# Perceiver kernel: experts in fp32 tiles of 64 slots in column halves, top-k scores in row halves, transposes and context products in other places

## The chip, the cores and the metric

The kernel runs on one core of one Trainium2 chip, as one launch. The metric is the device time in microseconds. The kernel before was run three times.

## The reference

512 tokens of 512 features pass through six blocks, each added to its input: cross attention of 16 heads on a context of 8192 x 384, an attention by distributions, a ternary feed-forward, a block with top-k cross attention, FiLM and a state space filter, causal attention, and experts. Two of them matter here.

Top-k cross attention (4 heads of 32, 8192 keys). For every token and head the 32 highest scores are kept, and their softmax, averaged over the heads, weighs the context:

```
scores = jnp.where(vision_mask[:, None, None, :], scores, -jnp.inf)
topv, topi = jax.lax.top_k(scores, K_TOP)
probs = jax.nn.softmax(topv, axis=-1)
attn = jnp.zeros_like(scores).at[bi, hi, ti, topi].set(probs)
attn_mean = attn.mean(axis=1)
V = x_vision @ Wv
c_t = jnp.einsum('btg,bgd->btd', attn_mean, V)
```

Experts (32 experts, 512 to 1024 to 512, top 1) beside a shared expert of the same size:

```
shared_out = _swiglu(x, shared_gate_w, shared_up_w, shared_down_w)
logits = x @ gate_w
topk_ids = jnp.argmax(logits, axis=-1)
scores = jax.nn.sigmoid(topk_val)[:, None]
xs = x * scores
g = _grouped_mm(sorted_x, routed_gate_w, tokens_per_expert)
u = _grouped_mm(sorted_x, routed_up_w, tokens_per_expert)
d = _grouped_mm(jax.nn.silu(g) * u, routed_down_w, tokens_per_expert)
```

On the drawn inputs the routing gives 239 tokens to one expert, 141 to another, between 1 and 31 to 16 others, and none to the remaining 14.

## The kernel before

The phases run one after another with a barrier between them; each engine has its own program written out by hand, and semaphores join them. Queues of the DMAs are SP's, and GpSimd's for the stores of the keys.

**Top-k, `topk_projections` and `topk_context`.** Keys of two heads share 64 rows in DRAM, with the mask as row 65 (`AUG`). The queries `qz` are stored per head with zeros in the other head's rows, so that one matmul over 65 rows gives one head's scores (line 1509). Tokens come in 4 tiles of 128 (`tt`), each with 4 heads (`h`), and the 8192 keys in 8 blocks of 1024 (`g`). For each head VectorE takes the maxima of each 256 scores (`candidates`, line 1651), picks the 32nd largest from them (`select`, lines 1657 to 1675), and masks the exponentials that ScalarE has written to PSUM (`mask`, line 1711); GpSimd adds the heads to `acc` (line 1639). While one head is masked, TensorE computes the scores of the next (`scores`) and ScalarE copies them out (line 1566). When the next head is the first of a tile, `acc` is also turned, 128 columns at a time (`turn`, line 1520), copied to `accT` (line 1571), and multiplied with the context (`times_context`, line 1529), 16 context blocks a tile. Before, the turn of block g - 2 stands behind the scores of block g, and a context block stands behind every second score block of every head, those of the first head included.

**Experts, `experts`.** Routing puts tokens on slots; an expert with n tokens gets the ceiling of n / 128 tiles, and a tile works with one expert's weights, 3 x 2 MB in fp32, of which there are two sets in SBUF. The number of tiles is a register (`n2`, tiles in pairs). Every weight is split into a high and a low bf16 part: ScalarE rounds (`high`, line 2506), VectorE subtracts for gate and up (`low`, line 2609), GpSimd for down (line 2667). A product is three bf16 matmuls per chunk (`TERMS`). Each tile on TensorE: gate products (`up`, line 2441), `spread` of the tile before (line 2452), up products, `gather` of the next tile (line 2432), transposes of the hidden values (line 2472), down products (line 2480). `spread` is added to X on VectorE each tile. SP loads the next weights when their parts are made (`w_low`). The shared expert (lines 2414 and 2420) stands between the routing and this loop and takes the second set of weights.

```
for half in range(2):
    for c in range(DC):
        for a, w in TERMS:
            ins = pe.matmul(ps[:, 2 * m + half, :], xep[:, a, c, :],
                            wp[m][:, w, c, half * 512:(half + 1) * 512],
                            start=(c == 0 and a + w == 0), stop=(c == DC - 1 and a == 1))
```

Two other lines of the kernel have shapes that the change uses, both in `causal_attention`: line 2104 takes 64 rows of the array for each of two heads, line 2129 writes 64 output partitions for each of two heads. Line 2107 adds the causal mask over the whole array.

## Time and profile before

| | us |
|---|---|
| median of 3 runs | 4121.19 |
| lowest, highest | 4117.82, 4132.44 |
| profiled execution | 4130.45 |
| its span, first to last instruction | 4128.8 |

In the profiled execution TensorE is busy for 3319.5 us (80%), VectorE 2791.7 (68%), ScalarE 2102.0 (51%), GpSimd 413.7 (10%), at a mean granted TensorE clock of 0.909 of full speed. Busy shares are means over very different phases: the heads of the first cross attention take from about 330 to 1900 us, the top-k stage from 2257 to 2967, the experts the time from 3487 to the end. A stage's own rows say what sets its pace. An fp32 matmul is two instructions in the trace. In the rows, PE is TensorE, PEld its weight loads, DVE VectorE, ACT ScalarE, POOL GpSimd, and xN counts instructions merged in one row.

### The profile page before, as it was taken

Reading aid. Unit: us, or ns where it says so; the run is one execution under the profiler, and the core shown is the slowest. Engines: PE = TensorE matmul, PEld = TensorE weight load, DVE = VectorE, ACT = ScalarE, POOL = GpSimd, SP = SyncE. Lnnn points to the kernel's source line nnn. Section 1 sums busy time; section 2 is a strip of 40 time slices with the busy share of each in tenths; the row PEclk is TensorE's granted clock in tenths of the full one; section 3 lists DMA queues with packets and bytes.
Section 4 is the critical chain, followed back from the end, with each engine's and each line's share of the span. In section 5 each row is a group of like instructions: output and inputs, shape, how many; then the busy total and the mean of one; then the engine's idle time right before and its main releaser. Section 6 shows DMA issues by size and latency. Waiting matters only on the chain. (4 is left out here: it accounts for less than half of the span.)

```text
span 4128.8 us, 68727 instructions
## 1 busy us (share of the span) xinstructions
PE 3319.5 (80%) x24243; PEld 1925.2 (47%) x24544; DVE 2791.7 (68%) x3813; ACT 2102.0 (51%) x2591; POOL 413.7 (10%) x162
## 2 busy tenths in 40 slices
PE   0477989898989898999436878778698697988887
PEld 0464656565656565655222433434343344444443
DVE  8927787878797978785371667667241334288988
ACT  5416676767676767674322454555201023165655
POOL 0000000000000000000001133243100000033332
PEclk9968999999999999999667878888899898999999
DMA  3414040404040403130205434345512201186765
GB/s 129 145 80 154 24 132 16 145 7 142 7 141 15 132 26 121 42 105 23 94 18 181 149 116 142 119 128 152 203 41 94 95 1 64 61 326 249 258 244 213
DMA packets 140362, 468.22 MB, mean 113 GB/s; under 512 B 15563, under 2 KB 36555, under 8 KB 134507
## 3 DMA queue, kind: packets, MB, share of 16 engines
q1 hardware_dynamic: 138862, 461.83, 33.4%
q0 software_dynamic: 1344, 4.26, 0.4%
q8 instruction: 104, 1.70, 0.2%
q14 instruction: 52, 0.43, 0.0%
HBM read 426.13 MB, written 19.99 MB: 108 GB/s over the span
## 5 line engine op out<-in xcount | busy, mean ns | idle before, releaser
L705 DVE TENSOR_TENSOR xh_prob_low<-xh_prob 128x1024 bf16<-128x1024 f32 x512 | 625.7, 1226 | 178.1 <-ACT xh_prob L599 178.1
L599 ACT ACTIVATE xh_prob<-xh_ps 128x1024 f32<-128x1024 f32 x512 | 522.9, 1024 | 272.8 <-PE xh_ps L505 260.9
L502 PE MATMUL xh_ps<-xh_v_parts,xh_prob 128*128 (+1 forms) x4096 | 422.0, 220 | 0.3 <-DVE xh_prob_low L705 0.3
L505 PE MATMUL xh_ps<-xh_v_parts,xh_prob_low 128*128 (+1 forms) x4096 | 409.0, 192 | 0.0
L492 PE MATMUL xh_ps<-xh_q_low_max,xh_k_high_one 128*128 128x512 bf16 x1024 | 389.0, 380 | 18.3 <-ACT xh_q_low_max L592 12.0
L502 PEld LDWEIGHTS xh_ps<-xh_v_parts,xh_prob 128*128 128x128 bf16 x4096 | 367.9, 97 | 57.9 <-DVE xh_prob_low L705 0.4
L574 ACT CAST xh_prob<-xh_ps 128x1024 bf16<-128x1024 f32 x384 | 375.8, 1014 | 27.1 <-PE xh_ps L481 22.3
L505 PEld LDWEIGHTS xh_ps<-xh_v_parts,xh_prob_low 128*128 128x128 bf16 x4096 | 362.1, 98 | 57.5
L1509 PE MATMUL tk_ps<-tk_keys,tk_qs 65*128 65x512 f32 x512 | 287.3, 708 | 113.7 <-ACT tk_scores L1566 94.8
L490 PE MATMUL xh_ps<-xh_q_high,xh_k_parts 128*128 128x512 bf16 x896 | 340.6, 380 | 4.1 <-ACT xh_prob L599 4.1
L444 PE MATMUL xh_ps<-xh_ctx,x_wk 128*128 128x512 bf16 x1033 | 251.5, 388 | 62.9 <-DVE xh_k_parts L651 49.5
L459 PEld LDWEIGHTS xh_ps<-x_wv,xh_ctx 128*128 128x128 bf16 x4608 | 266.4, 100 | 54.2 <-issue 54.2
L459 PE MATMUL xh_ps<-x_wv,xh_ctx 128*128 128x128 bf16 x4608 | 286.9, 223 | 0.0
L1639 POOL TENSOR_TENSOR tk_acc<-tk_acc,tk_kept 128x1024 f32<-128x1024 f32 x96 | 225.6, 2355 | 461.8 <-DVE tk_kept L1711 461.8
L673 DVE TENSOR_TENSOR xh_prob<-xh_prob 128x1024 bf16<-128x1024 bf16 x360 | 246.3, 689 | 26.5 <-ACT xh_prob L574 15.6
L2667 POOL TENSOR_TENSOR moe_wd_parts<-moe_wd,moe_wd_parts 128x2048 bf16<-128x2048 f32 x40 | 163.5, 4108 | 993.3 <-ACT moe_wd_parts L2506 993.3
L1529 PE MATMUL tk_ps<-tk_ctx,tk_accT 128*128 128x384 f32 x640 | 248.7, 536 | 6.5 <-DMA tk_ctx<-ctxN 6.3
L1651 DVE MAX8 tk_cand<-tk_scores 128x8 f32<-128x256 f32 x512 | 179.8, 414 | 100.2 <-ACT tk_scores L1566 100.2
L1509 PEld LDWEIGHTS tk_ps<-tk_keys,tk_qs 65*128 65x128 f32 x512 | 110.0, 222 | 247.2 <-issue 129.0
L1711 DVE SCALAR_TENSOR_TENSOR tk_kept<-tk_scores,tk_small,tk_ps 128x512 f32<-128x512 f32 x192 | 134.1, 740 | 102.8 <-ACT tk_ps L1583 102.8
L444 PEld LDWEIGHTS xh_ps<-xh_ctx,x_wk 128*128 128x128 bf16 x1152 | 105.1, 98 | 203.9 <-issue 88.1
L481 PE MATMUL xh_ps<-xh_k_parts,xh_q_high 64*128 64x512 bf16 x1024 | 158.9, 389 | 41.1 <-DVE xh_tmax L664 31.1
(465 smaller groups left out, 5372.7 us busy)
## 6 DMA issues: line engine op xcount, KB each, us to landing
xh_ctx<-ctx_parts SPq DMA_DIRECT2D x132, 768.0 KB, 4.3
tk_ctx<-ctxN SPq DMA_DIRECT2D x80, 768.0 KB, 4.2
moe_wg<-E_rg SPq DMA_DIRECT2D x22, 2048.0 KB, 7.9
moe_wu<-E_ru SPq DMA_DIRECT2D x22, 2048.0 KB, 7.9
moe_wd<-E_rd SPq DMA_DIRECT2D x22, 2048.0 KB, 8.3
tk_keys<-topk_keys SPq DMA_DIRECT2D x66, 520.0 KB
xh_k_high_one<-xh_k_parts SPq DMA_DIRECT2D x256, 64.0 KB, 2.0
ssm_context<-ctxT SPq DMA_DIRECT2D x16, 768.0 KB, 5.5
```

The source lines that it names most:

```text
L444: ins = pe.matmul(ps[:, 0, :], wk[:, w, c, pr * P:(pr + 1) * P], ctxb[u][:, a, c, :], start=(c == 0 and a + w == 0), stop=(c == VC - 1 and ...
L459: ins = pe.matmul(ps[:, v_bank(b), g * P:(g + 1) * P], ctxb[b % NCB][:, a, c, g * P:(g + 1) * P], wv[:, w, c, pr * P:(pr + 1) * P], start= ...
L490: pe.matmul(ps[:, 2 + 2 * (u % 2) + h, :], k1[h][:, bass.ds(gt * P, P)], q1[h][:, :], start=True, stop=False)
L492: ins = pe.matmul(ps[:, 2 + 2 * (u % 2) + h, :], k2[h][:, bass.ds(gt * P, P)], q2[h][:, :], start=False, stop=True)
L502: pe.matmul(ps[:, b, at:at + 2 * XE + 1], phigh[u][:, h, t * P:(t + 1) * P], vv[:, gt, h, 0:2 * XE + 1], start=(first and at == 0), stop=F ...
L505: ins = pe.matmul(ps[:, b, at + XE:at + 2 * XE + 1], plow[u][:, h, t * P:(t + 1) * P], vv[:, gt, h, XE:2 * XE + 1], start=False, stop=last ...
L574: act.copy((rcopy if b else runner)[g - 1], ps[:, bank:bank + 2, :]).then_inc(rough_copied, 1)
L599: act.activation(prob[u][:, :, :], ps[:, 2 + 2 * (u % 2):4 + 2 * (u % 2), :], ACT.Exp, scale=XSCALE).then_inc(p_ready, 1)
L673: dve.tensor_tensor(runner[g - 1], runner[g - 1], rcopy[g - 1], ALU.max).then_inc(copy_used, 1)
L705: dve.tensor_tensor(plow[u][:, :, :], prob[u][:, :, :], phigh[u], ALU.subtract).then_inc(p_low, 1)
L1509: ins = pe.matmul(ps[:, 2 * (g % 2) + i, :], qs[:, h, :], kb[k % 2][:, (g % 2) * GW + i * 512:(g % 2) * GW + (i + 1) * 512], start=True, s ...
L1529: ins = pe.matmul(ps[:, ca_bank, 0:DV], accT[:, 4 * k + i, :], cn[k % 2][:, i, :], start=(k == 0 and i == 0), stop=(k == PT - 1 and i == 3))
```

## The change

- Experts: the bf16 parts are gone; gate, up and down are fp32 matmuls. A tile has 64 slots (`SLOTS`), and the two halves of a weight's columns go to partitions 0 to 63 and 64 to 127 of one PSUM bank (`HALF`). Down takes one half of the hidden chunks in each half of the array; the two halves are summed by `spread`, whose selection has the slot's number in both halves of the partitions. `spread` accumulates in PSUM on top of the shared expert's result over all tiles, and is added to X once.
- There are three sets of weights (`SETS`), loaded as soon as the product that used them is done. The number of tiles is rounded up to a multiple of three.
- The shared expert's up products start before the routing, whose matmuls stand between them. The shared expert uses the third set.
- Top-k: the keys in DRAM are 32 rows a head and the mask (`KR`), loaded twice a block piece to partitions 0 to 32 and 64 to 96, each half of a block's columns in one of them; the queries too. A score block is two matmuls of 33 rows in the two halves of the array's rows.
- The turn of `acc` lags by 4 blocks instead of 2 (`LAG`), one half ahead of the scores and one behind; the remaining turns follow the first head. Context blocks stand behind two of three score blocks of the other three heads, none with the first head. ScalarE's copies follow that order, and the copy of the finished context product moves to the next head.

```diff
-                for k in range(PT):
-                    sp.wait_ge(s_done, PT * 2 * tt + 2 * k + 2)
-                    load_keys((k + 2) % PT)
-                    sp.wait_ge(ca_done, PT * tt + k + 1)
-                    load_ctx((k + 2) % PT)
+                for h in range(KH):
+                    for g in range(NG):
+                        if g % 2:
+                            k = h * NPC + g // 2
+                            sp.wait_ge(s_done, PT * 2 * tt + 2 * k + 2)
+                            load_keys((k + 2) % PT)
+                        k = context_at(h, g)
+                        if k is not None:
+                            sp.wait_ge(ca_done, PT * tt + k + 1)
+                            load_ctx((k + 2) % PT)
...
+        LAG = NG // 2
+
+        def context_at(h, g):
+
+            turn, place = divmod(NG * (h - 1) + g, 3)
+            return 2 * turn + place if h and place < 2 else None
...
-                for i in range(2):
-                    ins = pe.matmul(ps[:, 2 * (g % 2) + i, :], qs[:, h, :],
-                                    kb[k % 2][:, (g % 2) * GW + i * 512:(g % 2) * GW + (i + 1) * 512],
-                                    start=True, stop=True)
+                for c in range(2):
+                    r = slice(64 * c, 64 * c + KR)
+                    ins = pe.matmul(ps[:, 2 * (g % 2) + c, :], qs[r, h, :], kb[k % 2][r, g % 2, :], start=True, stop=True)
...
+                        if h == 0 and g >= LAG:
+                            turn(tt, g - LAG, 0)
                         scores(tt, h, g)
-                        if h == 0:
-
-                            if g >= 2:
-                                turn(tt, g - 2, 0)
-                            if g % 2 and g > 1:
-                                times_context(tt, g // 2 - 1)
-                            if g >= 2:
-                                turn(tt, g - 2, 1)
-                        elif g % 2:
-                            times_context(tt, h * NPC + g // 2)
+                        if h == 0 and g >= LAG:
+                            turn(tt, g - LAG, 1)
+                        k = context_at(h, g)
+                        if k is not None:
+                            times_context(tt, k)
...
-                pool.dma_start(keys_dram[2 * KE:AUG, k, :], mask[:, :]).then_inc(mask_stored, 16)
+                pool.dma_start(keys_dram[KE:KR, h, :], mask[:, :]).then_inc(mask_stored, 16)
...
+            for u in range(SETS):
+                e = expert(slice(u, u + 1))
+                for m in range(3):
+                    if u == SETS - 1:
+                        if m == 0:
+                            sp.wait_ge(s["g_done"], FCE)
+                        if m == 2:
+                            sp.wait_ge(s["shared_done"], 1)
+                    load(e, u, m)
+            with sp.Fori(1, rounds) as i:
+                for u in range(SETS):
+                    e = expert(bass.ds(SETS * i + u, 1))
+                    for m, used in enumerate((s["up_g_done"], s["up_u_done"], s["down_done"])):
+                        sp.wait_ge(used, SETS * i + u - SETS + 1)
                         load(e, u, m)
...
+            def up(i, u, m, done):
+                pe.wait_ge(w_loaded[m][u], 16 * i + 16)
+                for c in range(DC):
+                    for k in range(2):
+                        ins = pe.matmul(ps[HALF[k], G_BANK + m, :], xe[:, c, :],
+                                        whole[u][m][:, c, k * 512:(k + 1) * 512],
+                                        start=(c == 0), stop=(c == DC - 1), skip_group_check=True)
                 ins.then_inc(done, 1)
...
+                    up(i, u, 0, s["up_g_done"])
                     spread(j)
+                    up(i, u, 1, s["up_u_done"])
                     gather(j + 1)
+                    pe.wait_ge(s["h_ready"], j + 1)
+                    for k in range(FCE // 2):
+                        ins = pe.transpose(ps[:, G_BANK + k // 2, k % 2 * P:(k % 2 + 1) * P], hh[:, k * P:(k + 1) * P], ident[:, :])
...
+                    for c in range(FCE // 2):
+                        if c % 2 == 0:
+                            pe.wait_ge(hT_ready[c // 2], j + 1)
+                        for k in range(2):
+                            ins = pe.matmul(ps[HALF[k], DOWN_BANK, :], hT[:, c, HALF[k]],
+                                            whole[u][2][:, k * (FCE // 2) + c, :],
+                                            start=(c == 0), stop=(c == FCE // 2 - 1), skip_group_check=True)
...
                     dve.wait_ge(s["gathered"], j + 1)
                     select(j + 1)
-                    add_spread(j)
-                    low(j + 1, 1 - u, 0, 0)
                     dve.wait_ge(s["silu_ready"], j + 1)
                     dve.wait_ge(s["up_u_done"], j + 1)
+                    dve.tensor_tensor(hh[:, :], gs, ps[:, U_BANK, :], ALU.mult).then_inc(s["h_ready"], 1)
+                    dve.wait_ge(s["hT_done"], 2 * j + 2)
+                    dve.tensor_copy(hT[:, 2:4, :], ps[:, U_BANK, 0:2 * P].rearrange("p (c r) -> p c r", c=2)
+                                    ).then_inc(hT_ready[1], 1)
```

## Rows read from the trace of the kernel before

**Rows 1.** The page, busy time of each engine, share of the span, instructions
```profile
PE 3319.5 (80%) x24243; PEld 1925.2 (47%) x24544; DVE 2791.7 (68%) x3813; ACT 2102.0 (51%) x2591; POOL 413.7 (10%) x162
```

**Rows 2.** Timeline of VectorE at line 1657: start us, us, instruction, idle before
```profile
2296.55 0.21 DVE L1657 TENSOR_REDUCE tk_small<-tk_cand 128x1 f32<-128x32 f32 x1 [0.21 <-DVE tk_cand L1651]
...
2370.61 0.21 DVE L1657 TENSOR_REDUCE tk_small<-tk_cand 128x1 f32<-128x32 f32 x1
2408.50 0.21 DVE L1657 TENSOR_REDUCE tk_small<-tk_cand 128x1 f32<-128x32 f32 x1
2460.27 0.21 DVE L1657 TENSOR_REDUCE tk_small<-tk_cand 128x1 f32<-128x32 f32 x1 [3.00 <-issue]
...
2733.32 0.21 DVE L1657 TENSOR_REDUCE tk_small<-tk_cand 128x1 f32<-128x32 f32 x1
2780.35 0.21 DVE L1657 TENSOR_REDUCE tk_small<-tk_cand 128x1 f32<-128x32 f32 x1 [0.21 <-DVE tk_cand L1651]
2813.56 0.21 DVE L1657 TENSOR_REDUCE tk_small<-tk_cand 128x1 f32<-128x32 f32 x1
```

**Rows 3.** Timeline of TensorE in an ordinary pass, 2384 to 2406 us
```profile
2384.53 7.19 PE L1509 MATMUL tk_ps<-tk_keys,tk_qs 65*128 65x512 f32 x8 [7.96 <-ACT tk_scores L1566]
2391.52 4.89 PE L1529 MATMUL tk_ps<-tk_ctx,tk_accT 128*128 128x384 f32 x8
2396.24 3.60 PE L1509 MATMUL tk_ps<-tk_keys,tk_qs 65*128 65x512 f32 x8
2399.68 2.75 PE L1529 MATMUL tk_ps<-tk_ctx,tk_accT 128*128 128x384 f32 x8
2402.26 3.60 PE L1509 MATMUL tk_ps<-tk_keys,tk_qs 65*128 65x512 f32 x8
```

**Rows 4.** Timeline of TensorE and ScalarE at the end of a fourth pass
```profile
2458.80 0.66 PE L1520 MATMUL tk_ps<-ident,tk_acc 128*128 128x128 f32 x4 [0.68 <-ACT tk_accT L1571]
...
2459.49 0.59 ACT L1571 COPY tk_accT<-tk_ps 128x512 f32<-128x512 f32 x1 [0.74 <-PE tk_ps L1520]
```

**Rows 5.** Timeline of TensorE in the causal attention, up to 3384.3 and to 3392 us
```profile
3391.31 1.08 PE L2129 MATMUL ca_ps<-ca_probT,ca_v 128*64 128x512 f32 x4
...
3383.15 1.13 PE L2104 MATMUL ca_ps<-ca_qk 64*128 64x512 f32 x4
3384.21 0.28 PE L2107 MATMUL ca_ps<-ca_tri,ca_identb 128*128 128x128 bf16 x2
```

**Rows 6.** Timeline of the shared expert and of one tile of the expert loop
```profile
3541.76 3.60 PE L2414 MATMUL moe_ps<-moe_yT,moe_wg 128*128 128x512 f32 x8
...
3791.52 5.34 PE L2441 MATMUL moe_ps<-moe_wg_parts,moe_xeT_parts 128*128 128x512 bf16 x24
...
3803.61 1.95 PE L2432 MATMUL moe_ps<-moe_sel,moe_xs_parts 128*128 128x128 bf16 x32
...
3808.36 1.01 ACT L2522 COPY moe_hT_parts<-moe_ps 128x1024 bf16<-128x1024 bf16 x1 [0.25 <-PE moe_ps L2472]
```

**Rows 7.** Windows: us, busy by engine, then granted clock, DMA share, GB/s
```profile
3402.00:3488.00 86.00, 72.90 (x366) 36.04 (x364) 42.53 (x106) 34.90 (x98) 0.00 (x0) 1.00 0.00 1
3615.00:3640.00 25.00, 22.15 (x136) 11.55 (x140) 17.35 (x19) 16.86 (x13) 8.12 (x2) 1.00 1.03 406
3943.00:4043.00 100.00, 87.78 (x511) 44.15 (x519) 87.29 (x69) 63.15 (x45) 32.80 (x8) 0.93 0.70 251
```

**Rows 8.** Instructions on moe_ps: ns min/median/max, first and last start us
```profile
L2414 PE MATMUL moe_ps<-moe_yT,moe_wg x64: 592/592/1061, 3527.0 to 3579.1; 128*128 128x512 f32 x64
L2420 PE MATMUL moe_ps<-moe_wd,moe_wd_parts x64: 592/592/697, 3584.5 to 3611.7; 128*128 128x512 f32 x64
L2441 PE MATMUL moe_ps<-moe_wg_parts,moe_xeT_parts x470: 379/379/379, 3615.5 to 4097.6; 128*128 128x512 bf16 x157
L2452 PE MATMUL moe_ps<-moe_down_parts,moe_selT x158: 376/379/379, 3620.4 to 4119.7; 128*128 128x512 bf16 x158
```

**Rows 9.** DMA from 3490 to 3510 us, 40 slices of 0.5 us
```profile
GB/s 29 101 70 66 82 287 418 336 303 328 426 434 393 426 426 434 410 410 434 418 426 410 401 410 410 385 385 389 389 389 385 389 393 385 385 340 168 49 0 0
```

More of the change, by code:

```diff
@@ L2383, in _, with shared_up @@
             ins.then_inc(s["logit_done"], 1)
+            shared = whole[SETS - 1]
+            def shared_up(n):
+                b = 2 * (n % 2)
+                if n >= 2:
+                    pe.wait_ge(s["a_ready"], n - 1)
+                for m in range(2):
+                    for c in range(DC):
+                        ins = pe.matmul(ps[:, b + m, :], shared[m][:, c, n * P:(n + 1) * P], YT[:, c, :],
+                                        start=(c == 0), stop=(c == DC - 1))
+                ins.then_inc(s["g_done"], 1)
+            pe.wait_ge(s["shared_loaded"], 48)
+            shared_up(0)
             pe.wait_ge(s["hot_ready"], 1)
@@ L2405, in _ @@
             ins.then_inc(s["slots_done"], 1)
[L2407 to L2416 removed]
+            for n in range(4, FCE):
+                shared_up(n)
             pe.wait_ge(s["a_ready"], FCE)
@@ L2451, in spread @@
                     for a in range(2):
-                        ins = pe.matmul(ps[:, 4 + t, :], selT[:, t * P:(t + 1) * P], dp[:, a, :],
-                                        start=(a == 0), stop=(a == 1))
+                        ins = pe.matmul(ps[:, OUT_BANK + t, :], selT[:, t * P:(t + 1) * P], dp[:, a, :],
+                                        start=False, stop=last and a == 1, skip_group_check=True)
                 ins.then_inc(s["spread"], 1)
@@ L2476, in _ @@
[L2476 to L2481 removed]
+                    pe.wait_ge(s["h_ready"], j + 1)
+                    for k in range(FCE // 2):
+                        ins = pe.transpose(ps[:, G_BANK + k // 2, k % 2 * P:(k % 2 + 1) * P], hh[:, k * P:(k + 1) * P], ident[:, :])
+                        if k % 2:
+                            ins.then_inc(s["hT_done"], 1)
@@ L2482, in _ @@
                     ins.then_inc(s["down_done"], 1)
-            spread(2 * n2)
+            spread(SETS * rounds, last=True)
         @block.scalar
@@ L2655, in _ @@
-            add_spread(2 * n2)
-        @block.gpsimd
-        def _(pool):
-            pool.wait_ge(s["plan_ready"], 1)
-            n2 = pool.value_load(turns_i[0:1, 0:1], min_val=1, max_val=MAXT // 2)
-            with pool.Fori(0, n2) as i:
-                for u in range(2):
-                    j = 2 * i + u
-                    for half in range(2):
-                        pool.wait_ge(w_high[2], 2 * j + half + 1)
-                        cs = halves(2, half)
-                        pool.tensor_tensor(wp[2][:, 1, cs, :], whole[u][2][:, cs, :], wp[2][:, 0, cs, :],
-                                           ALU.subtract).then_inc(w_low[2], 1)
+            dve.wait_ge(s["spread"], SETS * rounds + 1)
```

357 lines of the change are left out of this document (144 added, 213 removed).

## The prediction

> **What bounds the kernel now.** I read the page's busy lines first [rows 1]. TensorE is the busiest engine at 80% of the span; no engine fills it, so the bound has to be read stage by stage. Two stages are changed.
>
> The top-k stage runs from 2257 to 2967 us. It is 4 query tiles of 4 heads. A head's pass on VectorE begins with the reduce at line 1657, so the timeline of that line gives the length of each pass [rows 2]. There are 16. The fourth pass of the first tile takes 51.8 us (2408.50 to 2460.27), of the third 47.0 (2733.32 to 2780.35), the one between lies between them; I use 49.6. The first three of a tile take together 112.0 us (2296.55 to 2408.50), the later tiles up to 2 us less, so about 37 each; I use 111.2. The shortest pass is the 33.2 us from 2780.35 to 2813.56; I take it as VectorE's floor, since TensorE never stood still ahead of it. In an ordinary pass [rows 3] TensorE is idle for 7.96 us while VectorE picks the 32 largest, starts again 13.9 us after the pass began (2370.61 to 2384.53), and runs at half clock until about 2396. In it, 8 score instructions need 7.19 us there and 3.60 us later, 8 context instructions 4.89 and 2.75 us. From 2384.5 to 2405.7 it never waits, and the pass ends 2.8 us later with the last copy and max: an ordinary pass is set by TensorE's work after the pick. At full clock a score block is 1.72 us (half of 3.44), a context block 2.6 us, so from the third block to the eighth 6 x 1.72 + 2 x 2.6 = 15.5 us, plus 5.7 us lost to the half clock (11.4 us at half), is 21.2, as seen. In the fourth pass the transposes of the sum (0.66 us) and their copies (0.59 us) take turns on one PSUM bank, 1.33 us a turn, and context blocks stand between them [rows 4].
>
> The expert stage: 20 tiles of 128 slots from 3615.5 until the last spread, whose last matmul starts at 4119.7 [rows 8]: 25.1 us each. Gate and up are 24 bf16 matmuls of 512 columns each, 5.2 us, 0.216 a matmul; gather is 1.95 [rows 6]. DMA runs at 406 GB/s in the first 25 us and at 251 later [rows 7], so it is not the bound.
>
> **Part 1: column halves in the experts.** The core of it is whether two fp32 matmuls of 64 output partitions run side by side. The trace has that shape in the causal attention [rows 5]: line 2129, fp32 in column halves, four instructions of 512 columns in 1.08 us. Four such instructions one after another need 4 x 0.43 us (8 in 3.60 us less the 0.16 us tail, line 2414 [rows 6]) and the tail, 1.88 us. So they overlap wholly: 0.43 us for a pair of instructions, 0.86 us for a pair of fp32 matmuls. The clock was 1.00 over the 86 us that hold such pairs [rows 7], so half-wide instructions need not bring it down.
>
> A tile after the change is then: gate, up and down 4 pairs each, 4 x 0.86 = 3.43 us, three times, 10.3 us; spread 8 bf16 matmuls, 1.73 us; gather 32 instructions. They have 64 columns instead of 128, and the trace has none such; the same 32 weight loads stay, so I take the 1.95 us of line 2432, the lower end being half of it, 0.98. Transposes: 4 in 0.43 us, then two quarter-size copies on ScalarE and VectorE, ScalarE's queued behind the copy of the gathered tile. Nearest rows are the 1.01 us copies of four times that size [rows 6]; I take 1.1 us for transposes and wait, bounds 0.9 and 1.9. Four changes between whole and half array: the spacing inside and between lines 2104 and 2107 [rows 5] leaves little for one (bounds 0 and the 0.16 us tail), I take 0.1 each. Sum 10.3 + 1.73 + 1.95 + 1.1 + 0.4 = 15.5 us a tile, bounds 13.9 and 16.5; with half-clock spells as now (0.93 in the loop) 17.5. The product of gate and up (one VectorE instruction of 512 columns, below the 1.01 us of line 2522's 1024) lies under the gather; the eviction of the down product, three such instructions, under the next gate's 3.43 us. The splits of the weights are gone from ScalarE, VectorE and GpSimd; they were beside TensorE's work, so I count nothing for them.
>
> The Trainium skill (TensorEngine Tiling, Key Properties) states that a change of tiling mode drains TensorE, which speaks against this loop with its four changes a tile. Line 2107's whole-array matmul starts on the spacing of the halves before it, so the trace shows no such price above the 0.16 us; at that price it is 0.65 us a tile instead of 0.4, 6 us in all.
>
> **Tiles.** The routing puts 239 and 141 tokens on two experts and 1 to 31 on 16 others. Tiles of 128: 2 + 2 + 16 = 20. Tiles of 64: 4 + 3 + 16 = 23, rounded up to 24 by three sets. The loop is 24 x 15.5 = 372 us.
>
> **Weights.** A tile still loads 6.29 MB. At 406 GB/s [rows 7] that is 15.5 us, just the tile's time. Three tiles are there or nearly there when the loop starts, 21 are left: 3608 + 21 x 15.5 = 3934, ahead of TensorE's end at 3977. TensorE binds as long as a tile's load takes under 17.4 us. The Trainium skill (DMA: Bandwidth & Descriptors, its opening table) gives a limit of about 358 GB/s from HBM for one core. This trace moved 406; by the page's figure a load would be 17.6 us (an estimate from that page) and the loop would end some 5 us later.
>
> **Part 2: the shared expert moved ahead.** Now its products start at 3527.0, behind the routing [rows 8]. After the change it starts once its weights have landed, near 3510 (the flow ends at 3509 [rows 9], after the logits). 8 x 6.87 us of up products, 5 us of routing matmuls put between them (an estimate: 30 instructions of at most 128 columns at 0.11 to 0.22 us), 3 us for the half clock at the start: 3573. 1.4 us for the last product, 27.6 us of down (3584.5 to 3611.7 and one matmul [rows 8]), 2.8 us for gather and copy: the loop starts at 3605 against 3615.5, 10.5 us earlier. VectorE does its products of the shared part between routing steps, each 0.69 us, under TensorE's 6.87. The routed loads come later, about 3537 (they wait for the table, now behind three shared products); 12.6 MB take 31 us, done by 3570. The third set waits for the shared expert, the last of it until 3602; it is wanted 25 us or more after 3605.
> The last spread's last matmul starts at 3605 + 372 + 2 + 1.5 = 3980.5 against 4119.7: **139 us less**.
>
> **Part 3: scores in row halves.** Line 2104 is that shape (K = 64 instead of 33) in fp32: 4 instructions in 1.13 us, followed at 1.06 us by the next group [rows 5]. So a score block goes from 1.72 to 1.06 us (bounds 0.86 and, one after another, 1.72). Contexts move out of the first head's scores: 16 blocks over 24 score blocks, two of three. After the pick: the second pass of a tile has 6 x 1.06 + 3 x 2.6 = 14.2 us (15.5 now), the third 6 x 1.06 + 4 x 2.6 = 16.8. With the same 13.9, 5.7 and 2.4 us they take 36.2 and 39. In the first pass TensorE first does 8 late turns, 10.6 us, so it doesn't idle; I take 34, near the floor. Together 109.2 against 111.2: 8 us less over four tiles. The two copies of the queries instead of one (+0.6 us a tile) and the twice as many key DMAs on SP's queue (0.33 us each) lie beside this.
>
> **Part 4: turns late, no context in the fourth pass.** ScalarE has 1.30 + 1.00 + 2 x 0.59 = 3.48 us a block for the last four blocks, against 2.8 of VectorE. 33.2 + 4 x 0.7 = 36, and 2 for waits of the turns at half clock: 38 against 49.6 on average, three times: 35 us less. The first scores of all (2257 to 2296.55) lose three contexts and a third of their score time: 8 us less. ScalarE's 4 additional scalings and the doubled stores on GpSimd's queue ahead of it (0.55 us each): 2 us more. The last pass has the same 16 turns and 16 contexts on TensorE: 0. Sum **49 us less**; lower bound all passes at the floor, 95, upper bound 20.
>
> **Sum.** The profiled execution took 4130.45 us (span 4128.8), 9 us above the median of 4121.19, which no row explains; 4130.45 - 139 - 49 = 3942. On the median it is 3933.
>
> **Rivals.** (a) The halves don't overlap: the same stationary data and two moving streams from one tensor, unlike line 2129, could be taken in order. Then a tile is 15.5 + 10.3 = 25.8 us, the loop 619, 247 more: 4180, slower. It decides from 23.3 us a tile on, where both gains are eaten. Against it: rows 5. (b) Loads bind: at 330 GB/s, between the 250 of the loop and 406, 19.1 us a load, end of the loop 4009: 3965. Against it: 25 us at 406 [rows 7]. (c) In the top-k stage TensorE has less to do, idles longer and its clock stays at half through the passes: the second and third pass are then 13.9 + 28 to 34 + 2.4, 7 and 12 us longer than now, four times each, 75 us, against 41 less in the rest of the stage: 4121 - 139 + 34 = 4016. For it: the half-speed rows behind the pick [rows 3]. (d) The clock is at half in the expert loop too: 14.6 us of TensorE work a tile doubled, 30 us: 4280, slower. Against it: 1.00 in the causal attention [rows 7]. (e) As forecast in the experts, but the fourth pass stays set by the turns, no gain in the stage: 3982.
>
> **Numbers.** Forecast 0.67, (a) 0.05, (b) 0.06, (c) 0.08, (d) 0.03, (e) 0.11. The forecast's own range: experts -37 (13.9 us a tile, then met by the loads) to +48, top-k -46 to +29: 3860 to 4005; at 8 in 10 with (b) and (e) inside, 3870 to 4020. A measurement of this kernel tells about 0.5%, 21 us, from no change. Slower (a), (d) 0.08; same 0.02; faster 0.90.
>
> **What the changed profile would show.** Pairs of lines for gate, up and down a few ns apart, and 8 instructions of 512 columns in about 1.9 us; 15 to 16 us from one spread to the next, DMA near 400 GB/s through the loop; granted clock near 1.00 there; first gate product of the tiles near 3605 less what the top-k stage gave; fourth passes of 36 to 40 us, others 34 to 39. Wrong if TensorE waits for loads, or if the gather or the transposes' copies take over 3 us a tile more.

## The result, and the profile after

The changed kernel takes 3937.62 us (median of four runs, 3934.53 to 3939.39); the kernel before, run beside it, 4125.41. The ratio is 0.9549, 95% interval 0.9535 to 0.9563: 4.5% faster. The prediction was 3933. The profiled execution took 3934.53 us, its span is 3932.7, 196.1 less than before.

The busy lines of the page, to hold against [rows 1]:

```profile
PE 3149.1 (80%) x23916; PEld 1783.0 (45%) x24192; DVE 2416.3 (61%) x3728; ACT 1834.6 (47%) x2471; POOL 258.4 (7%) x140
```

TensorE has 170 us less to do, and its share is still 80%. VectorE lost 375 us and ScalarE 267, GpSimd 155, the work of the splits among it. What the splits alone cost was not tried, but they were not all beside TensorE's work. In the loop of before TensorE waited for VectorE to split the hidden values (us in total, times, longest), 34.5 us in the 20 tiles:

```profile
PE moe_ps L2472 <- DVE moe_h_parts L2642: 22.9, 20, 2.0
PE moe_ps L2472 <- DVE moe_h_parts L2644: 11.6, 20, 0.6
```

**Experts.** The timeline of one tile (start us, us, instruction, idle before; TensorE and the three copies):

```profile
3734.16 3.63 PE L2444 MATMUL moe_ps<-moe_wg,moe_xeT 128*64 128x512 f32 x16
...
3737.95 1.67 PE L2455 MATMUL moe_ps<-moe_down_parts,moe_selT 128*128 128x512 bf16 x7 [0.16 <-issue]
...
3739.55 3.65 PE L2444 MATMUL moe_ps<-moe_wu,moe_xeT 128*64 128x512 f32 x16
3743.14 1.11 PE L2436 MATMUL moe_ps<-moe_sel,moe_xs_parts 128*128 128x64 bf16 x32
...
3744.10 0.66 PE L2471 MATMUL moe_ps<-ident,moe_hh 128*128 128x128 f32 x4
3744.28 0.37 ACT L2498 COPY moe_xeT<-moe_ps 128x256 f32<-128x256 f32 x1 [5.86 <-PE moe_ps L2436]
3744.57 0.37 ACT L2510 COPY moe_aT<-moe_ps 128x256 f32<-128x256 f32 x1
3744.79 0.42 DVE L2613 COPY moe_aT<-moe_ps 128x256 f32<-128x256 f32 x1 [0.75 <-PE moe_ps L2471]
3745.09 3.65 PE L2479 MATMUL moe_ps<-moe_wd,moe_aT 128*64 128x512 f32 x16 [0.33 <-ACT moe_aT L2510]
```

From one gate to the next it is 14.38 us (3734.16 to 3748.54). A product is 16 instructions in 3.6 us, the half-wide instructions running in pairs. The gather is 0.96 us, from its start to the transposes', where it was busy for 1.95 [rows 6]. The instructions on moe_ps (ns min/median/max, first and last start) give the loop, and a window (as in [rows 7]) its clock and its DMA:

```profile
L2444 PE MATMUL moe_ps<-moe_wg,moe_xeT x384: 592/592/642, 3575.9 to 3909.8; 128*64 128x512 f32 x192
L2455 PE MATMUL moe_ps<-moe_down_parts,moe_selT x175: 378/379/380, 3579.7 to 3924.3; 128*128 128x512 bf16 x175
```

```profile
3700.00:3800.00 100.00, 96.55 (x637) 40.46 (x644) 22.19 (x70) 12.88 (x28) 0.00 (x0) 1.00 1.03 402
```

The loop takes 348.4 us (3575.9 to 3924.3) where it took 504.2 [rows 8]: 155.8 us. TensorE is busy for 96.55 of 100 us at full clock, and beside it the DMA is full: a tile's 6.29 MB at 402 GB/s need 15.65 us, more than TensorE's 14.38. The first gate product of the tiles comes 103.5 us after the logits' matmuls began (3472.4) where it came 116.2 after (3499.3): 12.7 more. Experts: about 168 us less.

**Top-k.** Starts of the passes, to hold against [rows 2]:

```profile
2289.20 0.21 DVE L1679 TENSOR_REDUCE tk_small<-tk_cand 128x1 f32<-128x32 f32 x1 [0.21 <-DVE tk_cand L1673]
2328.71 0.21 DVE L1679 TENSOR_REDUCE tk_small<-tk_cand 128x1 f32<-128x32 f32 x1
2362.62 0.21 DVE L1679 TENSOR_REDUCE tk_small<-tk_cand 128x1 f32<-128x32 f32 x1
2399.13 0.21 DVE L1679 TENSOR_REDUCE tk_small<-tk_cand 128x1 f32<-128x32 f32 x1
2443.43 0.21 DVE L1679 TENSOR_REDUCE tk_small<-tk_cand 128x1 f32<-128x32 f32 x1 [3.24 <-issue]
```

The first three passes of this tile take 39.5, 33.9 and 36.5 us, the fourth 44.3. From the first to the sixteenth pass it is 570.4 us against 593.5. With the first scores (8.9 less), the longer projections (5.4 more) and the last pass until the next stage (1.7 more) the stage gives 25 us, not the 49 forecast. The fourth pass, TensorE in the timeline and in a window:

```profile
2413.02 4.24 PE L1522 MATMUL tk_ps<-tk_keys,tk_qs 33*128 33x512 f32 x8 [10.30 <-ACT tk_scores L1573]
...
2424.75 1.12 PE L1531 MATMUL tk_ps<-ident,tk_acc 128*128 128x128 f32 x4 [0.68 <-ACT tk_accT L1577]
2425.80 2.08 PE L1522 MATMUL tk_ps<-tk_keys,tk_qs 33*128 33x512 f32 x4
2427.81 1.11 PE L1531 MATMUL tk_ps<-ident,tk_acc 128*128 128x128 f32 x4
2429.60 1.12 PE L1531 MATMUL tk_ps<-ident,tk_acc 128*128 128x128 f32 x4 [0.68 <-ACT tk_accT L1577]
```

```profile
2413.00:2443.00 30.00, 23.20 (x65) 10.33 (x66) 18.87 (x44) 20.05 (x29) 16.56 (x8) 0.50 0.09 28
```

The eight late turns then take 1.79 us each, and the last starts at 2451.83, 8.4 us into the next pass, under its pick. The clock is still at half behind them. The next pass's first context product takes 5.4 us, the second 2.8:

```profile
2454.89 5.44 PE L1540 MATMUL tk_ps<-tk_ctx,tk_accT 128*128 128x384 f32 x8
...
2461.32 2.85 PE L1540 MATMUL tk_ps<-tk_ctx,tk_accT 128*128 128x384 f32 x8
```

### The profile page after: what moved, and what is told of

The parts are those of the page before. It is cut to its first block and busy times, and to the rows that moved or that the text cites. A ratio compares the mean times of both kernels' runs of the same rounds, so it can differ in the third digit from the quotient of the medians.

```text
span 3932.7 us, 67821 instructions
## 1 busy us (share of the span) xinstructions
PE 3149.1 (80%) x23916; PEld 1783.0 (45%) x24192; DVE 2416.3 (61%) x3728; ACT 1834.6 (47%) x2471; POOL 258.4 (7%) x140
## 5 line engine op out<-in xcount | busy, mean ns | idle before, releaser
L444 PE MATMUL xh_ps<-xh_ctx,x_wk 128*128 128x512 bf16 x1033 | 249.8, 386 | 62.7 <-DVE xh_k_parts L651 49.6
L1522 PE MATMUL tk_ps<-tk_keys,tk_qs 33*128 33x512 f32 x512 | 177.9, 799 | 133.8 <-ACT tk_scores L1573 107.3
L1540 PEld LDWEIGHTS tk_ps<-tk_ctx,tk_accT 128*128 128x128 f32 x640 | 126.3, 208 | 141.8 <-issue 77.7
L651 DVE TENSOR_TENSOR xh_k_parts<-xh_ps,xh_k_parts 64x512 bf16<-64x512 f32 x256 | 176.2, 688 | 15.7 <-ACT xh_k_parts L561 10.2
L1599 ACT ACTIVATE tk_ps<-tk_scores,tk_small 128x512 f32<-128x512 f32 x256 | 166.7, 684 | 41.0 <-DVE tk_kept L1733 31.5
```

Source lines behind the costliest of these rows:

```text
L444: ins = pe.matmul(ps[:, 0, :], wk[:, w, c, pr * P:(pr + 1) * P], ctxb[u][:, a, c, :], start=(c == 0 and a + w == 0), stop=(c == VC - 1 and ...
L1540: ins = pe.matmul(ps[:, ca_bank, 0:DV], accT[:, 4 * k + i, :], cn[k % 2][:, i, :], start=(k == 0 and i == 0), stop=(k == PT - 1 and i == 3))
```

## The experiments

Times are medians of four runs, but for one; each ratio is against the kernel before in runs beside it, whose median lay between 4125 and 4131, so a difference of two ratios can lie up to 7 us from that of the medians that I use. In the code a line with - is the changed kernel's and one with + the run's, and ... stands for what is left out.

**1. The two halves of the change apart.** The top-k section of before with the experts of after:

> After's experts with the top-k section as it was before. Theory (the traces' account: experts 168 us less, top-k section 25 us less, and the two add up): about 4125 - 168 = 3957 us, 18 to 28 us above the changed kernel; the loop of tiles of 64 stays at 14.4 us a tile. Rival A (my forecast's split, 139 and 49): 3982 or more. Rival B (the row halves and late turns bring nothing in sum): 3938, as the changed kernel.

3952.8 us, ratio 0.9584 (0.9560 to 0.9608): 15 us above the changed kernel, below the 18 to 28 expected. Its passes, the same instructions as before, ran from 2290.33 to 2874.25 us, 583.9 where the profile of before had 593.5. So 10 of the 25 us that the two traces show for top-k are not the change's. The experts' share of 168 stands, and rival A is out. So is rival B: the fastest of these runs, 3949.3, is slower than the slowest of the changed kernel, 3939.4.

**2. The new order without the row halves.** Keys and queries are laid out as before, too.

```
-                for c in range(2):
-                    r = slice(64 * c, 64 * c + KR)
-                    ins = pe.matmul(ps[:, 2 * (g % 2) + c, :], qs[r, h, :], kb[k % 2][r, g % 2, :], ...)
+                for i in range(2):
+                    ins = pe.matmul(ps[:, 2 * (g % 2) + i, :], qs[:, h, :],
+                                    kb[k % 2][:, (g % 2) * GW + i * 512:(g % 2) * GW + (i + 1) * 512], ...)
```

> The changed kernel with whole-array scores and the keys laid out as before; late turns and moved context blocks stay. Theory (TensorE sets the passes after the pick): a score block costs 0.66 us more at full clock, 6 of them a pass in 8 ordinary passes = 32 us; 8 blocks of the first scores 5 us; the fourth pass at half clock 1.3 us a block, 8 blocks, 3 times = 31 us; less 5 us for the keys' fewer stores ahead of the section: 4000 us (3980 to 4010), which is slower than the top-k section of before with the same experts. Rival (ScalarE's scalings, turns' copies and exponents set the passes, not the scores): within 10 us of the changed kernel, 3930 to 3950.

4010.28 us, ratio 0.972 (0.9696 to 0.9744), at the upper edge of the theory (4010): 57 us slower than the first run, which has the same scores in the old order. TensorE in its fourth pass:

```profile
2454.92 1.12 PE L1531 MATMUL tk_ps<-ident,tk_acc 128*128 128x128 f32 x4 [0.74 <-ACT tk_accT L1577]
2455.83 3.62 PE L1520 MATMUL tk_ps<-tk_keys,tk_qs 65*128 65x512 f32 x4
2459.24 1.06 PE L1531 MATMUL tk_ps<-ident,tk_acc 128*128 128x128 f32 x4
2461.04 1.12 PE L1531 MATMUL tk_ps<-ident,tk_acc 128*128 128x128 f32 x4 [0.74 <-ACT tk_accT L1577]
```

The same chain of four with a score block of 3.6 us at half clock: 6.12 us a block. The ordinary passes are 42 to 45, 39 and 40.6 us.

**3. The halves kept from being neighbours.**

```
-                for c in range(DC):
-                    for k in range(2):
+                for k in range(2):
+                    for c in range(DC):
                         ins = pe.matmul(ps[HALF[k], G_BANK + m, :], xe[:, c, :],
...
```

(the same in the down product)

> In gate, up and down of each tile of 64 all instructions of the one column half are issued, then all of the other, instead of alternately; same instructions and same results. Theory (an instruction of one half runs beside the next one of the other half only when they stand next to each other in the queue): each product takes 6.9 us instead of 3.65, a tile 24.4 us, 24 tiles 240 us more: 4180 us. Rival (a half-wide fp32 instruction is itself cheaper, whatever stands beside it, as it would be if the pitch of 0.22 us were its own cost): no change, 3938 us.

One run, 4024.58 us, between the theory's 4180 and the rival's 3938. From the first gate to the last spread it is 436.6 us (3577.9 to 4014.5), 3.7 us a tile more. Where down meets the next gate:

```profile
3739.84 0.64 PE L2444 MATMUL moe_ps<-moe_wg,moe_xeT 128*64 128x512 f32 x1
...
3740.26 0.59 PE L2479 MATMUL moe_ps<-moe_wd,moe_aT 128*64 128x512 f32 x1
...
3740.32 0.59 PE L2444 MATMUL moe_ps<-moe_wg,moe_xeT 128*64 128x512 f32 x1
...
3740.69 0.59 PE L2479 MATMUL moe_ps<-moe_wd,moe_aT 128*64 128x512 f32 x1
...
3740.74 0.59 PE L2444 MATMUL moe_ps<-moe_wg,moe_xeT 128*64 128x512 f32 x1
...
3747.02 5.42 PE L2444 MATMUL moe_ps<-moe_wu,moe_xeT 128*64 128x512 f32 x16
```

The next instruction of the same half still starts 0.43 us later; the overlap is what halves the product. But it does not need neighbours: gate's first instructions, queued behind the end of down, run between down's last ones. In the up product 16 instructions take 5.42 us, the time of 12 in a row (11 x 0.43 + 0.59 = 5.3): four pairs overlap. My theory's 6.9 us was too strict, the rival's "no change" wrong. The Trainium skill (TensorE: Matmul & The Clock Gate, The mechanism) has matmuls start and end strictly in program order, only weight loads being pulled ahead; by that the up product would be 6.6 us (an estimate: 7 x 0.43, then 7 x 0.43 and 0.59). This trace doesn't agree: it took 5.42, and gate's matmul of 3739.84 started ahead of down's of 3740.26, which stands before it in the program.

**4. Two sets of weights.**

```
-SETS = 3
+SETS = 2
```

> The changed kernel with two sets of expert weights in flight instead of three. Theory (the loads need 15.65 us a tile at the 402 GB/s of the loop and TensorE 14.38; only the lead of three sets hides it): the lead is spent after some tiles and then each tile takes the load's 15.65 us, and a set can be refilled only once its tile is done: 20 to 40 us more, 3958 to 3978, with TensorE waiting for weights. Rival (the DMA has reserve and 402 GB/s is only what is asked of it): 3938, the same.

3954.59 us, ratio 0.9576 (0.9553 to 0.9599): 17 us more, just under the 20 to 40. The waits of TensorE in the loop (us in total, times, longest), and a window of it:

```profile
PE moe_ps L2444 <- DMA moe_wg<-E_rg: 10.2, 10, 1.1
```

```profile
3800.00:3900.00 100.00, 89.55 (x572) 35.10 (x575) 21.03 (x67) 11.64 (x25) 0.00 (x0) 1.00 1.03 402
```

In each of the last ten tiles the gate waits 1.0 us, the difference of 15.65 and 14.38 but for 0.25. So with three sets, too, a tile's loads take 1.3 us longer than TensorE's work; the lead of three tiles hides it for these 24 tiles. The loop is 12.4 us longer (3585.8 to 3946.6). The other 5 us are no cost of the edit that a trace shows: the ratios differ by 11 us only, and the first pass of the top-k stage, ahead of anything that the edit touches, starts 5.7 us later in this trace (2294.9 for 2289.2).

**5. Work to hold the clock in the fourth pass.** Ten matmuls, identity by identity with 512 columns, into the turns' bank; they compute nothing that is used.

```
+                        if h == 0 and g == 2:
+                            fill(10)
                         if h == 0 and g >= LAG:
```

> The changed kernel with 10 unneeded fp32 matmuls of 512 columns (identity by identity, into the bank of the turns, which is overwritten after) ahead of the third score block of the fourth pass: about 8.6 us of TensorE work at full clock, laid into its 10.3 us of standing still during the pick. Theory (the fourth pass takes 44 us because TensorE goes through it at half clock: 4.85 us a block of turn, scores, turn): the granted clock stays near 1.00 in the fourth pass, a block takes about 3.4 us as ScalarE's and VectorE's work allow, the pass 36 to 39 us, 15 to 25 us less in all: 3915 to 3923 us. Rival A (the one bank of the turns, with ScalarE's copies, sets the block): clock up, but the pass stays 42 to 44 us, 3930 to 3940. Rival B (the clock falls in spite of the added work, which then lies on the path at half speed): 3940 to 3960.

3940.67 us, ratio 0.9552 (0.9531 to 0.9573): no gain. It is rival B's clock and its lower edge, but the added work lay in the pick, on no path. Windows in the pick and behind it:

```profile
2403.00:2416.00 13.00, 11.96 (x28) 4.70 (x26) 8.42 (x28) 7.03 (x13) 4.46 (x2) 0.86 0.07 21
2416.00:2444.00 28.00, 20.59 (x62) 9.78 (x63) 16.78 (x40) 17.93 (x26) 14.36 (x7) 0.51 0.09 30
```

The clock came up in the pick and held to its end. Then came one score block of 1.1 us and 1.0 us of waiting for ScalarE, and in the next block it fell (1.3 us, and 1.1 for the turn behind it, as at half clock); the blocks were 4.85 us again. Standing still in the pick was not the only cause. A second try, with nine matmuls in the pick, put one more unneeded matmul behind the score blocks:

```
+                        if h == 0 and 2 <= g < NG - 1:
+                            if g == 2:
+                                pe.wait_ge(ca_out, tt)
+                            fill(1, ca_bank)
```

> The changed kernel with 9 unneeded fp32 matmuls of 512 columns in the pick of the fourth pass, as in the run that filled the pick alone, and one more behind each of its score blocks but the first two and the last. Theory (the clock falls in the fourth pass because TensorE works in less than half of the first blocks' time, each waiting for ScalarE's copy; the work inside the blocks keeps it up): granted clock near 1.00 to the end of the pass, 3.0 to 3.6 us a block instead of 4.85, late turns 1.33 instead of 1.79: fourth pass 38 to 40, first pass 37, 15 to 30 us less in all, 3908 to 3923. Rival (each added matmul lies on the chain and the clock falls anyway): 3945 to 3960.

3952.26 us, ratio 0.9569 (0.9551 to 0.9587): the rival. The three score blocks behind the pick ran at full clock; then TensorE waited 2.6 us for ScalarE's copies, behind it the turns took the 1.1 us of half clock, and each added matmul made a block 6.66 us instead of 4.85.

**6. A second bank for the turns.**

```
-                pe.wait_ge(accT_ready, 2 * (NG * tt + g) + c)
+                end = isinstance(tt, int) and tt == NT
+                pe.wait_ge(accT_ready, 2 * NG * tt + (2 * g + c if end else max(2 * g + c - 1, 0)))
+                if g == 0 and c == 1 and not end:
+                    pe.wait_ge(ca_out, tt)
+                bank = ca_bank if c and not end else turn_bank
...
```

> The changed kernel, but the turns of the sum go alternately to two PSUM banks (the second is the one of the context sum, free in that pass), so that TensorE no longer waits 0.68 us for ScalarE's copy. Theory (in the fourth pass the wait for the one bank is part of the chain of 4.85 us a block, and the 8 turns left over take 1.79 us each into the next pass): 4.3 us a block, four blocks, and 8 turns at 1.1 us, so the late turns end 7 us sooner, inside the pick; fourth pass 42 instead of 44, first pass 36 to 38 instead of 39 to 41: 12 to 20 us less, 3918 to 3926. Rival (TensorE's work at half clock alone sets it, or ScalarE's copies do): within 5 us of the changed kernel.

3915.84 us, ratio 0.9478 (0.9459 to 0.9497): 22 us less, a little more than the 12 to 20 expected. TensorE in the fourth pass:

```profile
2427.34 2.08 PE L1522 MATMUL tk_ps<-tk_keys,tk_qs 33*128 33x512 f32 x4
2429.34 1.97 PE L1535 MATMUL tk_ps<-ident,tk_acc 128*128 128x128 f32 x8
2431.24 2.08 PE L1522 MATMUL tk_ps<-tk_keys,tk_qs 33*128 33x512 f32 x4
2433.25 1.97 PE L1535 MATMUL tk_ps<-ident,tk_acc 128*128 128x128 f32 x8
2435.15 2.08 PE L1522 MATMUL tk_ps<-tk_keys,tk_qs 33*128 33x512 f32 x4
2437.16 6.91 PE L1535 MATMUL tk_ps<-ident,tk_acc 128*128 128x128 f32 x36
```

The rows still show half clock, but the block is 3.9 us, the fourth pass 40.4, and the late turns end at 2444.0, 1.2 us after the next pass began. The first pass is 34 to 36 us instead of 38 to 41. Both ends of the gain are in these rows: the wait for one bank was on the path twice. With the unneeded matmuls in the pick on top (the same edit as in 5):

> The kernel with two banks for the turns, and in it the 10 unneeded fp32 matmuls in the pick of the fourth pass (into the first turn bank, overwritten after). With one bank these did nothing, since the granted clock fell again once TensorE waited for ScalarE in the blocks that follow. Theory (with the second bank TensorE has 2.3 us of work at full clock in each 2.8 us block, so the clock holds and the block is set by VectorE): fourth pass 36 instead of 40.4, first pass up to 1 us less, 10 to 16 us less than with two banks alone, 3900 to 3906. Rival (the clock falls in the first three blocks, which have 1.1 us of TensorE work each, before any turn is due): as with two banks alone, 3916, or some us more.

3907.13 us, ratio 0.9456 (0.9440 to 0.9472). That looks like the gain expected, but the passes are the same to 0.1 us in the fourth (40.4, 40.3, 37.6) and all sixteen starts span 543.4 us against 545.3: the rest came ahead of the stage, whose first pass starts 6.9 us earlier in this trace, by no cause in the edit. The clock fell after the first two blocks again (0.56 from 2414 to 2434 us). The rival held, and no run held the clock up inside the fourth pass.

**7. Row halves in the old order.**

```
-                        k = context_at(h, g)
-                        if k is not None:
-                            times_context(tt, k)
+                        if h == 0:
+                            if g >= 2:
+                                turn(tt, g - 2, 0)
+                            if g % 2 and g > 1:
+                                times_context(tt, g // 2 - 1)
+                            if g >= 2:
+                                turn(tt, g - 2, 1)
+                        elif g % 2:
+                            times_context(tt, h * NPC + g // 2)
...
```

> The changed kernel (experts, keys and scores in row halves as changed) with the order of turns and context products that the kernel before had: turns two blocks behind the scores, four context products in each pass. Theory (the row halves bring the gain of the top-k section, the new order costs): a score block 0.66 us cheaper than in the kernel before at full clock gives passes of 33 to 35 us instead of 37 for the second and third, 33 instead of 33 to 36 for the first, 44 to 46 instead of 49 for the fourth: 30 to 45 us less than with the top-k section of before, 3908 to 3923, which beats the changed kernel by 15 to 30 us. Rival (the late turns and the moved contexts are needed: with fewer scores to do, TensorE falls to half clock in the ordinary passes too and the turns' bank sets the fourth pass): no better than the changed kernel, 3938 or more.

3919.01 us, ratio 0.949 (0.9468 to 0.9511), the time as forecast: 34 us below the first run and 19 below the changed kernel. The ordinary passes are all at 33 to 34 us, which I take as VectorE's floor; the fourth is 49.2, not the 44 to 46 expected, and nearly as long as with whole-array scores (49.8). Its window, behind the pick, to hold against the 0.50 of the changed kernel:

```profile
2407.00:2443.00 36.00, 29.20 (x96) 15.33 (x96) 20.00 (x46) 20.92 (x32) 17.39 (x8) 0.72 0.17 59
```

With the context products between the turns the clock comes back inside the pass, here and in the kernel before (0.76 from 2422 to 2460 us). In the new order it doesn't, in the changed kernel and in run 2 (0.50 from 2436 to 2471 us). Whether it is the context products gone or the later turns, no run separates.

So the new order, as it was changed, lost more in the ordinary passes (38 to 41 for the first, 36.7 for the third) than it gained in the fourth (44 for 49).

**8. The context products under the picks.** With two banks, one context behind the first score block of a pass and two or three behind the second, where TensorE would stand still. In the first form three of a tile's 16 go into the fourth pass of the next tile:

```
PLAN = {(1, 0): [0], (1, 1): [1, 2], (1, 4): [3], (2, 0): [4], (2, 1): [5, 6], (2, 4): [7],
        (3, 0): [8], (3, 1): [9, 10, 11], (3, 4): [12], (0, 1): [13, 14, 15]}
```

> Two banks for the turns, and the 16 context products laid where TensorE stands still: per pass one behind the first score block and two or three behind the second, that is under VectorE's pick, one later, and the last three of a tile under the pick of the next tile's fourth pass. Nothing is added, work is only moved. Theory (ordinary passes are set by TensorE's work after the pick and by the half clock behind its standing still): after the pick are left 6 score blocks of 1.06 and one or two contexts, 9 to 12 us, the clock stays near 1.00, and every ordinary pass comes down to VectorE's 33 to 34 us (now 35, 35, 37), the fourth from 40.4 to 36 to 38: 5 to 8 us a tile and pass set, 25 to 35 us less than with two banks alone, 3880 to 3890. Rival A (the context loads, 768 KB each and 4.3 us from issue to landing with two buffers, delay the third product in the pick beyond its end): passes of 35 to 37 stay, 3910 to 3920. Rival B (TensorE with contexts ahead of the pick's end is idle later in the pass, and the clock falls there): 3905 to 3915.

3903.56 us, ratio 0.9447 (0.9432 to 0.9463), 14 us above the theory's range. The ordinary passes came down to 33 to 34.6 as expected, but the fourth went up to 45:

```profile
2409.75 2.84 PE L1554 MATMUL tk_ps<-tk_ctx,tk_accT 128*128 128x384 f32 x8 [1.62 <-DMA tk_ctx<-ctxN]
2415.39 4.24 PE L1531 MATMUL tk_ps<-tk_keys,tk_qs 33*128 33x512 f32 x8 [2.80 <-ACT tk_scores L1594]
```

The third product waits for its load, and ScalarE's copy of the finished sum, for which the scores of the next block queue, waits for the product: the pass's third block starts 18.7 us after the pass began instead of 13.9. That is the wait of rival A, but in the fourth pass and not in the ordinary ones. Without the three carried over:

```
PLAN = {(1, 0): [0], (1, 1): [1, 2], (1, 4): [3], (1, 6): [4], (2, 0): [5], (2, 1): [6, 7, 8], (2, 4): [9],
        (3, 0): [10], (3, 1): [11, 12, 13], (3, 4): [14], (3, 6): [15]}
```

> As the run with contexts in the picks, but none carried into the next tile's fourth pass: 5, 5 and 6 contexts in the three ordinary passes. Theory: ordinary passes 33 to 35 us, the fourth pass as with two banks alone (40.4), so 8 to 12 us above the run that carries three: 3890 to 3900; the difference of the two is what the standing still before the fourth pass costs. Rival (the fourth pass is set by turns and copies whatever TensorE did before): both the same.

3890.21 us, ratio 0.9417 (0.9401 to 0.9433). The time lies in the range expected, but 13 us below the run that carries three and not above it: less is moved and more is won, the opposite of the theory. The ordinary passes are 33 to 35 us. What is left is the fourth, 40.4 as with two banks alone, where a block with turns takes 3.9 us and one without 2.6. So the last run lets the turns start later, 4 in the pass and 12 behind it, and the ordinary passes take 4, 6 and 6 context products:

```
-        LAG = NG // 2
+        LAG = 6
...
```

> As the run with contexts in the picks and none carried over, but the turns start six score blocks behind instead of four: 4 of the 16 turns lie in the fourth pass, 12 in the pick behind it, and the three ordinary passes have 4, 6 and 6 contexts. Theory (in the fourth pass a block with turns takes 3.9 us at half clock, one without 2.6, and the pick of 13.9 us behind it has room for 12 turns at about 0.86 us): two blocks fewer at 3.9, the fourth pass 38 instead of 40.4, the first one still 33 to 34: 5 to 9 us less in all, 3881 to 3885. Rival (12 turns and two score blocks, 12.5 us, with ScalarE's 12 copies of 0.59 us, run beyond the pick, and the first pass grows by what the fourth loses): 3890 or a few us more.

3883.77 us, ratio 0.9404 (0.9388 to 0.9419), as expected, and the fastest: 6.0% under the kernel before, 54 us under the changed one. Its passes:

```profile
2285.55 0.21 DVE L1701 TENSOR_REDUCE tk_small<-tk_cand 128x1 f32<-128x32 f32 x1 [0.21 <-DVE tk_cand L1695]
2319.07 0.21 DVE L1701 TENSOR_REDUCE tk_small<-tk_cand 128x1 f32<-128x32 f32 x1
2353.57 0.21 DVE L1701 TENSOR_REDUCE tk_small<-tk_cand 128x1 f32<-128x32 f32 x1
2387.86 0.21 DVE L1701 TENSOR_REDUCE tk_small<-tk_cand 128x1 f32<-128x32 f32 x1
2425.69 0.21 DVE L1701 TENSOR_REDUCE tk_small<-tk_cand 128x1 f32<-128x32 f32 x1 [3.01 <-issue]
```

33.5, 34.5, 34.3 and 37.8 us.

## Why the prediction was right, and where it was not

3933 was forecast and 3938 measured, but two errors of 25 to 30 us cancel in that: the experts gave 168 us instead of 139, the top-k stage 25 in the traces instead of 49 (15 by the timed difference of runs).

- **Overlap of the column halves** (0.43 us a pair, from rows 5): right; the products are 3.6 us from first to last end. Run 3 shows that the overlap is the gain. Rival (a) is out.
- **Gather**: the term that was mis-sized in the experts. I kept 1.95 us, from the same number of weight loads; it took 0.96, my lower bound of 0.98. From 128 to 64 columns its length halved with the columns, the weight loads being the same. 0.99 x 24 is 24 of the 29 us.
- **Transposes and copies**: 0.99 us for 1.1. **Changes between whole and half array**: 14.38 less 10.3, 1.73, 0.96 and 0.99 leaves 0.4 us for all four, as taken. The trace of the last run shows it singly (in that of the changed kernel one of the spread's eight matmuls is missing):

```profile
3654.77 3.63 PE L2466 MATMUL moe_ps<-moe_wg,moe_xeT 128*64 128x512 f32 x16
3658.33 1.90 PE L2477 MATMUL moe_ps<-moe_down_parts,moe_selT 128*128 128x512 bf16 x8
3660.16 3.65 PE L2466 MATMUL moe_ps<-moe_wu,moe_xeT 128*64 128x512 f32 x16
```

  From gate to spread it is 3.56 us where eight pairs need 3.44, from spread to up 1.83 where eight matmuls need 1.73: 0.1 us for a change. The Trainium skill (TensorEngine Tiling, Key Properties) has TensorE drained at a change of mode; the trace agrees as far as that each change costs something, 0.1 us.
- **Clock in the loop**: 1.00, rival (d) is out. **Start of the loop** 10.5 us earlier: 12.7.
- **Loads**: 15.5 us forecast, 15.65 by the windows; ready before TensorE's end, but "TensorE binds as long as a load takes under 17.4 us" holds by the lead of three sets alone (run 4). Rival (b) did not come about here. The Trainium skill (DMA: Bandwidth & Descriptors, its opening table) puts the limit from HBM at about 358 GB/s for a core; its section Bandwidth has a core that runs alone above that, at 425 in a 16 MB transfer. This loop moved 402 over 300 us, so for this kernel the opening table's figure was not the bound.
- **Ordinary passes**: 109.2 us for three was forecast, and 109.9, 109.1 and 109.4 came, 112.3 in the last tile. That is luck again, as single ones were off: the first 38 to 41 and not 34, the second and third 34.2 and 36.7, not 36.2 and 39. The late turns, 1.79 us each and not 1.33, started ahead of the pass and ended 9.5 us into it, no later than the 10.6 taken. What was left out is that the half clock outlasts them: the score block behind them takes 2.0 us instead of 1.06, the context product 5.4 instead of 2.8, 3.5 us in all. With the turns done earlier (run 6) the first pass is 34 to 36.
- **Fourth pass**: the step that failed. "ScalarE has 3.48 us a block ... 38 against 49.6" took ScalarE's work as the bound, with 2 us for the half clock. TensorE's chain was it: 4.85 us a block, passes of 44.3, 44.0 and 41.3 us, 19 us less in the three instead of 35. The same row of before that I cited [rows 4] shows the 0.68 us wait for the bank; I allowed 2 us for the half clock and the waits of four blocks, where the chain is 1.4 us a block longer than ScalarE's work, and nothing for the late turns in the pass behind. Run 6 shows the bank's share (4 us in the pass, 4 in the next); that 3.9 us remain where ScalarE has 3.48 I put down to the half clock, which no run lifted. The forecast also missed that the new order would stay at half clock: the pass of before had full speed back for part of the way (0.76), the new order has 0.50 behind the pick (run 7).
- **Projections**: 2 us forecast, 5.4 in the traces. From their first context product to the first score block it is 79.9 us before and 78.5 and 82.1 in runs 1 and 2, which store the keys as before; in the changed kernel it is 85.3, and 85.1 to 89.7 in the runs that store them its way. Which of the added stores or copies does it was not tried. The first scores gave 8.9 for 8.
- **Sums**: the second and third pass use 2.4 us for a pass's end where the reading of [rows 3] gives 2.8, 3 us in eight passes. 15.5 us at a clock of 0.93 are 16.7 us a tile, not 17.5. The range adds up to 3850 and 4010, not 3860 and 4005. None of it changes the outcome.
- **Rival (c)**, half clock throughout: half of it is true. The granted clock from 2300 to 2800 us fell from 0.82 to 0.74, yet the ordinary passes did not grow by it. **Rival (e)**, no gain in the fourth pass: the pass shrank by 6.4 us, the stage gained.

## What to carry to other kernels

When a chain through one PSUM bank stands beside a pause of TensorE, price it at half clock, bank wait included, before moving more work into it; a second bank gave 22 us here. Move existing work into a pause rather than out of the busiest stretch, and only as much as its loads can feed: the products of the ordinary passes laid under their picks gave 26 us on top, three of them carried into the fourth pass cost 13. Separate the parts of a change by a run each: here one part (the new order) cost 19 us and hid behind the other's gain. A forecast that lands within 5 us can hold two errors of 25.

## What the hardware showed that was not expected

- Matmuls of the two column halves overlap though three more of the first half stand between them in the queue: with eight of the one half ahead, the other half began beside the fifth (run 3, a single run). The 16 then take 5.42 us instead of 3.65.
- A bf16 matmul of 64 columns with its own 128 x 128 weight load takes 0.03 us in a row of 32 (0.96 us), against 0.06 with 128 columns.
- 10.4 us of TensorE work laid into the pick held the clock only until the first blocks behind it, with 1.0 us of waiting for ScalarE between them. From there to the end of the pass it was 0.51 with one bank for the turns (run 5) and 0.56 with two (run 6).
- The first score block of the top-k stage starts at 2257.7 to 2267.7 us in the traces of kernels that are alike up to there, so differences of some us have to be read inside the stage.
